# Weights read by rows, idle transposes paced by VectorE, and the first half's four chunks in a row

## The diff under test

The weights of Q, K and V are read in chunks of 128 consecutive rows of the array in memory, 256 KB each, where before one transfer took for each partition 4 KB (Q) or 8 KB (K and V) of its own. With that a partition of a chunk holds other channels than before. The normalised tiles are therefore written with their columns interleaved, and the LayerNorm scale and bias are loaded a second time in that order, by eight transfers of 128 single values each, issued by ScalarE ahead of the old one. The 12 idle transposes at the start and the one behind the first tiles become 24: 12, then 2, 3, 2 and 3, each after a step of VectorE's statistics on tiles 0 and 1, and 2 behind the transposes. All four chunks of the first half stand ahead of the transposes of tiles 2 and 3. The lists of the engines are put in another order in places; the core of the diff has the early ones.

```diff
@@ -69,7 +69,7 @@
 
 RAW_DVE = (2, 2)
 HALF = GT // 2
-FIRST_CHUNKS = 2
+FIRST_CHUNKS = 4
 
 
 LIN = 4
@@ -116,7 +116,9 @@
         minus_half = sb("minus_half", [P, TILES])
         spare = sb("spare", [P, 1])
         cols = sb("cols", [P, 6 * KC + FC])
-        ln1_g, ln1_b, bq, bk, ln2_g, ln2_b = (cols[:, i * KC:(i + 1) * KC] for i in range(6))
+        ln1_cols = sb("ln1_cols", [P, 2 * KC])
+        ln1_g, ln1_b = ln1_cols[:, 0:KC], ln1_cols[:, KC:2 * KC]
+        bq, bk, ln2_g, ln2_b = (cols[:, i * KC:(i + 1) * KC] for i in range(2, 6))
         b1_cols = cols[:, 6 * KC:]
         stats, moments = sb("stats", [P, 2, NT, 6]), sb("moments", [P, 2, NT, 2])
         var_eps, rstd = sb("var_eps", [P, 2, NT]), sb("rstd", [P, 2, NT])
@@ -227,7 +229,7 @@
 
         x_loaded = [sem(f"x{t}_loaded") for t in range(NT)]
         wq_split = [sem(f"wq{c}_split") for c in range(KC)]
-        wq_loaded, w_loaded = [sem(f"wq{c}_loaded") for c in range(2)], [None] + [sem(f"w{c}_loaded") for c in "kvo"]
+        wq_loaded, ln1_cols_loaded, w_loaded = [sem(f"wq{c}_loaded") for c in range(KC)], sem("ln1_cols_loaded"), [None] + [sem(f"w{c}_loaded") for c in "kvo"]
         w_hi_done = [sem(f"w{c}_hi_done") for c in "qkvo"]
         w_split = [None] + [sem(f"w{c}_split") for c in "kvo"]
         mask_loaded, cols_loaded, bv_loaded, bo_loaded, b2_loaded = (
@@ -272,6 +274,12 @@
 
         @block.sync
         def _(sp):
+
+
+            def load_rows(i, c, loaded):
+                rows = wqkvo[i].rearrange("p c h -> (p c) h")
+                sp.dma_start(w_raw[i][:, c], rows[c * P:(c + 1) * P]).then_inc(loaded, 16)
+
             def load_w1(n):
 
                 if n == 1:
@@ -290,15 +298,20 @@
                     sp.wait_ge(tile_done[NT - 1], n - 1)
                 sp.dma_start(w2_raw[n % 2][:, :, :], w2[n]).then_inc(w2_loaded[n % 2], 16)
 
-            for half in range(2):
-                for t in range(2 * half, 2 * half + 2):
-                    sp.dma_start(x[:, t, :], x_tiles[t]).then_inc(x_loaded[t], 16)
-                chunks = slice(2 * half, 2 * half + 2)
-                sp.dma_start(w_raw[0][:, chunks], wqkvo[0][:, chunks]).then_inc(wq_loaded[half], 16)
-            sp.dma_start(w_raw[1][:, :, :], wqkvo[1]).then_inc(w_loaded[1], 16)
+            sp.dma_start(x[:, 0, :], x_tiles[0]).then_inc(x_loaded[0], 16)
+            sp.dma_start(x[:, 1, :], x_tiles[1]).then_inc(x_loaded[1], 16)
+            load_rows(0, 0, wq_loaded[0])
+            load_rows(0, 1, wq_loaded[1])
+            sp.dma_start(x[:, 2, :], x_tiles[2]).then_inc(x_loaded[2], 16)
+            sp.dma_start(x[:, 3, :], x_tiles[3]).then_inc(x_loaded[3], 16)
+            load_rows(0, 2, wq_loaded[2])
+            load_rows(0, 3, wq_loaded[3])
+            for c in range(KC):
+                load_rows(1, c, w_loaded[1])
             for t in range(TILES, NT):
                 sp.dma_start(x[:, t, :], x_tiles[t]).then_inc(x_loaded[t], 16)
-            sp.dma_start(w_raw[2][:, :, :], wqkvo[2]).then_inc(w_loaded[2], 16)
+            for c in range(KC):
+                load_rows(2, c, w_loaded[2])
             sp.dma_start(bv_all[:, :], rows_dram[0].partition_broadcast(P)).then_inc(bv_loaded, 16)
             sp.dma_start(bo_all[:, :], rows_dram[1].partition_broadcast(P)).then_inc(bo_loaded, 16)
             sp.dma_start(mask[:, :, :], adj).then_inc(mask_loaded, 16)
@@ -420,42 +433,42 @@
             rstd_of(0, 1, 2, 2)
             wq_lo_of(1)
             rstd_of(0, 2, 4, 3)
+            fill_neg(0)
             weight_lo(1, slice(0, KC // 2))
             rstd_of(0, TILES, NT, TILES)
-            fill_neg(0)
             weight_lo(3, slice(0, KC))
             bias_x(0)
             bias_x(1)
             fill_neg(1)
...
@@ -479,19 +492,25 @@
 
         @block.scalar
         def _(act):
+            for g in range(2):
+                for c in range(KC):
+                    act.dma_start(ln1_cols[c:P:KC, g * KC:(g + 1) * KC],
+                                  cols_dram[:, g * KC + c].rearrange("(j p) -> p j", j=KC),
+                                  allow_slow_non_contiguous=True).then_inc(ln1_cols_loaded, 16)
             act.dma_start(cols[:, :], cols_dram).then_inc(cols_loaded, 16)
 
             def wq_hi_of(c):
-                act.wait_ge(wq_loaded[c // 2], 16)
+                act.wait_ge(wq_loaded[c], 16)
                 act.activation(w_hi[0][:, c, :], w_raw[0][:, c], ACT.Copy).then_inc(w_hi_done[0], 1)
 
             def weight_hi(i):
-                act.wait_ge(w_loaded[i], 16)
+                act.wait_ge(w_loaded[i], 16 * (KC if i < 3 else 1))
                 act.activation(w_hi[i][:, :, :], w_raw[i][:, :, :], ACT.Copy).then_inc(w_hi_done[i], 1)
 
             def first_hi(half, k):
                 tokens = slice(half * HALF, (half + 1) * HALF)
                 if half == 0 and k == 0:
+                    act.wait_ge(ln1_cols_loaded, 32 * KC)
                     act.wait_ge(cols_loaded, 16)
                 act.wait_ge(t_done, KC * half + k + 1)
                 act.activation(nxT_hi[0][:, k, tokens], first_t[k][:, tokens], ACT.Identity, scale=ln1_g[:, k:k + 1],
@@ -607,54 +626,54 @@
 
             act.wait_ge(filled, 2)
             act.activation(spare[:, :], minus_half[:, 0:1], ACT.Copy)
+            wq_hi_of(0)
+            wq_hi_of(1)
             first_hi(0, 0)
-            wq_hi_of(0)
             first_hi(0, 1)
-            wq_hi_of(1)
             first_hi(0, 2)
-            first_hi(0, 3)
+            wq_hi_of(2)
             first_raw(0, 2)
             first_raw(0, 3)
-            wq_hi_of(2)
             wq_hi_of(3)
+            first_hi(0, 3)
             first_hi(1, 0)
             first_hi(1, 1)
+            first_hi(1, 2)
             first_raw(1, 2)
-            first_hi(1, 2)
             first_hi(1, 3)
             first_raw(1, 3)
             weight_hi(1)
+            weight_hi(2)
             take_q(0, 0)
-            weight_hi(2)
             take_q(0, 1)
             take_q(0, 2)
+            weight_hi(3)
+            take_k(0, 0)
             affine(0, nxT_hi, nx_hi_done)
-            weight_hi(3)
-            take_q(0, 3)
             affine(0, nxT_raw, nx_done)
-            take_k(0, 0)
-            take_k(0, 1)
             affine(1, nxT_hi, nx_hi_done)
             affine(1, nxT_raw, nx_done)
+            take_q(0, 3)
+            take_k(0, 1)
+            take_k(0, 2)
             affine(2, nxT_hi, nx_hi_done)
             affine(2, nxT_raw, nx_done)
             affine(3, nxT_hi, nx_hi_done)
             affine(3, nxT_raw, nx_done)
-            take_k(0, 2)
             take_k(0, 3)
             exponent(0, 0)
             take_probT(0, 0)
             w2_hi_of(0)
+            w2_hi_of(1)
             exponent(0, 1)
             take_q(1, 0)
             take_q(1, 1)
-            take_k(1, 0)
...
@@ -745,13 +764,15 @@
 
             def ln_norm(t):
                 dve.wait_ge(rstd_done[0], 1 + min(t, 2) + (t >= TILES))
-                dve.tensor_scalar(z1[t // TILES][:, t % TILES, :], x[:, t, :], moments[:, 0, t, 0:1], rstd[:, 0, t:t + 1],
+                by_rows = z1[t // TILES][:, t % TILES, :].rearrange("n (p c) -> n p c", c=KC)
+                dve.tensor_scalar(by_rows, x[:, t, :].rearrange("n (c p) -> n p c", c=KC), moments[:, 0, t, 0:1], rstd[:, 0, t:t + 1],
                                   ALU.subtract, ALU.mult).then_inc(zn_done[0], 1)
 
             def nx_raw(half, k):
 
                 tokens = slice(half * HALF, (half + 1) * HALF)
                 if half == 0 and k == 0:
+                    dve.wait_ge(ln1_cols_loaded, 32 * KC)
                     dve.wait_ge(cols_loaded, 16)
                 dve.wait_ge(nx_hi_done, KC * half + k + 1)
                 dve.tensor_scalar(nxT_raw[0][:, k, tokens], first_t[k][:, tokens], ln1_g[:, k:k + 1], ln1_b[:, k:k + 1],
@@ -910,35 +931,35 @@
             ln_eps(1, 2)
             ln_norm(0)
             ln_norm(1)
+            wq_lo_of(0)
             nx_raw(0, 0)
-            wq_lo_of(0)
+            nx_raw(0, 1)
             first_lo(0, 0)
+            first_lo(0, 1)
             ln_stats(2)
+            wq_lo_of(2)
             ln_stats(3)
             ln_aggr(2)
             ln_aggr(3)
-            nx_raw(0, 1)
+            first_lo(0, 2)
             ln_eps(2, 4)
-            first_lo(0, 1)
-            first_lo(0, 2)
+            wq_lo_of(3)
+            first_lo(0, 3)
             ln_norm(2)
             ln_norm(3)
-            wq_lo_of(2)
-            wq_lo_of(3)
             nx_raw(1, 0)
+            first_lo(1, 0)
             nx_raw(1, 1)
-            first_lo(0, 3)
-            first_lo(1, 0)
             first_lo(1, 1)
             first_lo(1, 2)
             first_lo(1, 3)
             ln_stats(4)
             ln_stats(5)
             ln_stats(6)
+            ln_stats(7)
             ln_aggr(4)
             ln_aggr(5)
             ln_aggr(6)
-            ln_stats(7)
             ln_aggr(7)
             weight_lo(1, slice(KC // 2, KC))
```

(68 more changed lines are left out.)

## The program it belongs to

```python
nx = layernorm(x, ln1_g, ln1_b)                      # x: (128, 64, 512)
q, k, v = (nx @ W + b for W, b in ((Wq, bq), (Wk, bk), (Wv, bv)))   # 8 heads of 64
scores = where(adj_mask, q @ k.T / sqrt(64), -1e9)   # within a graph
x = x + (softmax(scores) @ v) @ Wo + bo
nx = layernorm(x, ln2_g, ln2_b)
out = x + gelu(nx @ W1 + b1) @ W2 + b2               # W1: 512 x 2048
```

## Baseline

| what | value |
|---|---|
| time, median of 3 | 293.48 us (292.9 to 293.65) |
| profiled execution | 293.44 us, span of the slowest core (core 2) 292.1 us |
| TensorE (PE) busy | 280.7 us, 96% of the span |
| VectorE, ScalarE, GpSimd busy | 158.9, 144.0, 131.3 us |
| granted TensorE clock, core 2: 5 to 10 us, 10 to 14 us, 14 to 16 us, then on | 0.81, 0.50, 0.76, 1.00 |
| core 2: span, mean granted clock | 292.1 us, 0.987 |
| core 4 | 290.6 us, 0.988 |
| core 5 | 291.7 us, 1.000 |
| the other five cores | 290.1 to 291.6 us, 0.997 to 1.000 |

### Its profile

One profiled execution on the slowest core, in us unless ns is written; L12 is line 12 of the kernel. 1 busy time (PEld: TensorE's weight loads), 2 busy tenths in 40 slices (PEclk: granted clock), 3 DMA queues, 4 the chain that ended last, 5 costly groups with the idle time before them and its releaser, 6 DMA issues.

```text
span 292.1 us, 5242 instructions; the slowest of 8 cores (290.1 to 292.1 us)
## 1 busy us (share of the span) xinstructions
PE 280.7 (96%) x1785; PEld 233.4 (80%) x1785; DVE 158.9 (54%) x227; ACT 144.0 (49%) x223; POOL 131.3 (45%) x103
## 2 busy tenths in 40 slices
PE   3899999999999799999999999999999999999994
PEld 3799888888888688878888888888888888888884
DVE  2798597844528999667636244153242342432463
ACT  2664941753551377677746363464354354542400
POOL 1315551195705105754596914736556358153000
PEclk9599999999999999999999999999999999999999
DMA  5997000400021000000204003003021030020034
GB/s 115 332 307 266 3 0 2 144 2 2 0 52 60 2 0 2 3 0 1 72 2 144 0 2 144 1 3 143 0 69 78 0 145 0 2 73 0 2 114 174
DMA packets 6218, 17.99 MB, mean 62 GB/s; under 512 B 816, under 2 KB 1200, under 8 KB 5808
## 3 DMA queue, kind: packets, MB, share of 16 engines
q1 hardware_dynamic: 6048, 17.63, 18.0%
q10 hardware_dynamic: 144, 0.02, 0.0%
HBM read 15.55 MB, written 2.10 MB: 60 GB/s over the span
## 4 chain that ended last, share of the span: by engine, by line
PE 89%; DMA 3%; DVE 2%; issue 2%; POOL 1%; ACT 1%; DVEq 0%; ACTq 0%; POOLq 0%; SPq 0%
PE lin L89 8%; PE lin L91 8%; PE lin L90 7%; PE ps_out L89 5%; PE ps_r L89 5%; PE ps_r L90 5%; PE ps_r L91 5%; PE ps_out L90 5%; PE ps_out L91 5%; PE ps_x L89 5%; PE ps_x L91 5%; PE ps_x L90 5%; PE ps_z L91 3%; PE ps_z L90 3%; PE ps_z L89 3%; PE lin L1096 2%
## 5 line engine op out<-in xcount | busy, mean ns | idle before, releaser
L876 DVE TENSOR_TENSOR x<-ps_r,x 128x512 f32<-128x512 f32 x30 | 20.8, 692 | 57.8 <-PE ps_r L91 57.8
L406 POOL TENSOR_TENSOR w_lo<-w_lo_raw,w_hi 128x1024 fp32r<-128x1024 f32 x7 | 17.0, 2426 | 33.2 <-ACT w_hi L555 33.2
L584 ACT ACTIVATE snaps<-ps_x 128x512 f32<-128x512 f32 x21 | 12.5, 598 | 37.9 <-PE ps_x L91 37.9
L866 DVE TENSOR_TENSOR h_lo<-h_lo_raw,h_hi 128x512 fp32r<-128x512 f32 x32 | 24.1, 759 | 12.6 <-ACT h_hi L606 12.5
L599 ACT ACTIVATE h_lo_raw<-h_lo_raw,cols 128x512 f32<-128x512 f32 x21 | 15.2, 723 | 22.0 <-DVE h_lo_raw L861 22.0
L89 PE MATMUL ps_out<-w_hi,h_lo 128*128 128x512 f32 x64 | 25.0, 390 | 0.3 <-DVE h_lo L866 0.3
L91 PE MATMUL ps_out<-w_hi,h_hi 128*128 128x512 f32 x64 | 24.9, 389 | 0.0
L90 PE MATMUL ps_out<-w_lo,h_hi 128*128 128x512 f32 x64 | 24.9, 389 | 0.0
L89 PE MATMUL ps_r<-w_hi,h_lo 128*128 128x512 f32 x60 | 23.5, 391 | 0.0
L90 PE MATMUL ps_r<-w_lo,h_hi 128*128 128x512 f32 x60 | 23.4, 390 | 0.0
L91 PE MATMUL ps_r<-w_hi,h_hi 128*128 128x512 f32 x60 | 23.4, 389 | 0.0
(11 more groups left out here) (189 smaller groups left out, 771.5 us busy)
## 6 DMA issues: line engine op xcount, KB each, us to landing
w_lo_raw<-in_w SPq DMA_DIRECT2D x16, 512.0 KB, 4.2
x<-in_x SPq DMA_DIRECT2D x8, 256.0 KB, 9.5
out<-x SPq DMA_DIRECT2D x7, 256.0 KB, 2.1
wq_lo_raw<-in_wqkvo SPq DMA_DIRECT2D x2, 512.0 KB, 8.6
wk_lo_raw<-in_wqkvo SPq DMA_DIRECT2D x1, 1024.0 KB, 11.2
wv_lo_raw<-in_wqkvo SPq DMA_DIRECT2D x1, 1024.0 KB, 13.9
wo_lo_raw<-in_wqkvo SPq DMA_DIRECT2D x1, 1024.0 KB, 16.5
bv_all<-in_rows SPq DMA_DIRECT2D x1, 256.0 KB, 13.9
```

What stands on the lines that cost most here:

```text
L406: pool.tensor_tensor(w1_lo[n % 2][:, 4:8], w1_raw[n % 2][:, 4:8], w1_hi[n % 2][:, 4:8].bitcast(F32), ALU.subtract).then_inc(w1s_split, 1)
L584: act.activation(snaps[:, j], ps_x[:, :], ACT.Copy).then_inc(snap_done[j], 1)
L866: dve.tensor_tensor(lo, raw, hi.bitcast(F32), ALU.subtract).then_inc(h_split[c], 1)
L876: dve.tensor_tensor(x[:, tile], acc_bank(n, tile), x[:, tile], ALU.add).then_inc(acc_added, 1)
```

## A guess before measuring

TensorE, busy for 96% of the span, was taken as the bound; 2.0 us less TensorE and a 0.5 us earlier start would almost all be lost to VectorE, level with it there, giving 293.2 us, range 291.9 to 294.8.

## Measured

The edit cost 5.7% of the run time.

| | before | after |
|---|---|---|
| time, median of 4 | 293.33 us (292.9 to 293.65) | 310.1 us (309.53 to 310.78) |
| profiled execution: span of the slowest core | 292.1 us (core 2) | 308.5 us (core 0) |
| spans of all cores | 290.1 to 292.1 us | 305.8 to 308.5 us |
| TensorE busy | 280.7 us | 286.1 us |

The changed kernel is slower by a ratio of 1.0574 (95% interval 1.0548 to 1.0599), 16.8 us. Each of the eight cores is longer, by 15.0 to 18.1 us. From 46 to 285 us TensorE of core 0 is busy for 237.6 us, and for 238.6 us in the kernel before, so the loss lies ahead of that.

What follows compares the result with a forecast made beforehand.

Steps and rivals of the forecast that it cites:

- the scattered load of the columns: LayerNorm columns at the start: 1,024 packets of 4 bytes at 14 ns, 0.9 us of every DMA engine beside x's first tile.
- the slower side: At the start: the scattered column load with ScalarE's eight extra issues gives 294.6 us; chance of slower 0.28.
- The eight issues: ScalarE's queue at the start: eight extra issues, counted with the 0.9 us of DMA time towards 294.6 us.
- the gain on TensorE: First 25.4 us: six query groups at full clock, 2.0 us less, and some 0.5 us earlier start; almost none reaches the end.
- VectorE's half of the split of Wk: Before the key units: ends at 24.84 us, 0.5 us before TensorE comes to it; TensorE waits until about 25.4 us as before.
- the first `nx_raw` of tiles 2 and 3: VectorE, after twelve groups, transposes and ScalarE: starts at 9.9 + 7.9 = 17.8 us in place of 17.23.
- the half microsecond that it expected to gain: Start of the first query matmul: all four chunks in a row let it start some 0.5 us earlier.
- The idle transposes: First six query groups: they fill the pause in which the clock fell; 2.9 us against 4.9, 2.0 us less TensorE.
- The table of the cores: Kernel before: core 4, with core 2's clock, is 1.5 us faster; core 5 at full clock only 0.4 us faster than core 2.

## Review

### Why the prediction was wrong

The changed kernel took 310.1 us (309.53 to 310.78) where 293.2 us were forecast, with a range of 291.9 to 294.8. The main cause is that the columns of LayerNorm, its scale and bias, come late. ScalarE issues eight scattered transfers of 128 values ahead of the old column transfer, 0.62 to 1.40 us each, so that one is issued at 7.26 us in place of 1.06, and then needs 8.75 us to land beside the weights, in place of 3.8. The first use of the columns moves from 9.46 to 16.15 us. With the columns in one transfer at the head, and all else of the change kept, the median span of cores 0 to 3, one die, is 294.6 us in place of 307.2.

**The step that failed** was the price of the scattered load of the columns, and with it the slower side. It was put as traffic: 14 ns for each of 1,024 packets, 0.9 us of every DMA engine beside the first tile of x, 294.6 us at worst. No packet delayed x: its statistics start at 3.80 us, earlier than before. The price is the issue and the place in the queues. The eight issues were named in the prediction, but as a small addition, not as the time at which the old transfer is issued, and its landing time was not asked at all. Two runs tell the two apart. With one column transfer and no scattered one, but issued at 6.0 to 6.6 us, it took 6.7 to 7.7 us to land, and the kernel took 310.14 us beside 296.82 for the kernel before on the same chip, 13.3 of the 16.8 us. With all 1,024 packets behind the columns, where nobody reads them, it took 299.47 us there. Each of these is one execution. The page "DMA: Bandwidth & Descriptors" of the Trainium skill, in the section "Queues, rings and completion order", states that a transfer's semaphore increment lands only after every earlier write of the same DMA engine, across its queues. The 8.75 us agree with such a wait behind the weights' writes, but no run here separates it from plain sharing of the engines.

**A second cost was not in the sum at all.** Once everything is 7 us late, VectorE's normalisation of tiles 4 to 7 meets GpSimd's split of Wo. In the list of the kernel before, ScalarE rounds Wo only after its first `nx_hi` of tiles 4 to 7, so the split could not run beside their normalisation; the change put the rounding ahead of it. No run put that one line back. One normalisation then takes 4.97 us in place of 0.86, two more 1.67 us each, and the four 8.87 us in place of 2.43. TensorE waits, and its granted clock is 0.59 from 42 to 50 us. Holding GpSimd's split until the tiles were normalised, with the columns still late, made the four take 3.12 us and the span 300.5 us in place of 307.2. With the normalised tiles written at unit stride, not interleaved, the long one still took 4.85 us. The page "SBUF — State Buffer" of the Trainium skill, in the section "Who interferes with whom", states that VectorE and GpSimd share a pair of SBUF ports under an exclusive lock, which `tensor_scalar` can need in its two-port mode, and that the one that comes second is blocked for the whole of the other's instruction. The trace agrees: the normalisation that started 0.24 us after GpSimd's 4.75 us took 4.97 us and ended some 0.5 us after it.

How the loss splits is less sure, as it depends on the chip and on the order of the steps. Told as what each kernel's cores 0 to 3 span above the kernel before as it was measured beside it, the changed kernel has 16.2 us (one profile of each), the one with GpSimd held 7.4, and the one with one column transfer about 1.5, with GpSimd held or not. Taken in that order the collision is 8.8 us (6.7 by the plain spans, 307.2 - 300.5), the late columns 5.9, and the rest of the change 1.5. Taken the other way, early columns remove 14.7 us and holding GpSimd nothing more: the collision happens only because the columns are late.

**That the gain on TensorE would not reach the end was right, and even too hopeful.** The prediction said that VectorE's half of the split of Wk, ending at 24.84 us, sets when the key units start, and that the first `nx_raw` of tiles 2 and 3 would start at 17.8 us in place of 17.23. With one column transfer and GpSimd held, core 0 runs its query groups behind the first one at 0.63 to 0.70 us, the full-clock pace, and VectorE is late all the same. Its timeline, beside that of core 0 of the kernel before:

```profile
15.67 1.95 DVE L763 TENSOR_SCALAR qT<-x,moments,rstd 128x512 f32<-128x512 f32 x2 [0.33 <-POOL rstd L346]
18.83 0.54 DVE L772 TENSOR_SCALAR nx_lo_raw<-ps_scores,cols 128x256 f32<-128x256 f32 x1 [1.22 <-ACT nx_hi L511]
...
24.15 2.29 DVE L782 TENSOR_TENSOR wk_lo<-wk_lo_raw,wk_hi 128x1024 fp32r<-128x1024 f32 x1
```

```profile
14.67 1.00 DVE L748 TENSOR_SCALAR qT<-x,moments,rstd 128x512 f32<-128x512 f32 x2 [0.33 <-POOL rstd L333]
...
16.89 1.04 DVE L757 TENSOR_SCALAR nx_lo_raw<-ps_scores,cols 128x256 f32<-128x256 f32 x2
...
22.50 1.99 DVE L767 TENSOR_TENSOR wk_lo<-wk_lo_raw,wk_hi 128x1024 fp32r<-128x1024 f32 x1
```

The split of Wk ends at 26.44 us, on that core before at 24.49, 1.95 us later; TensorE waits 1.5 us and starts the key units at 26.59 us in place of 25.03. The span is 293.0 us in place of 290.4 on another chip. Two normalisations take 1.95 us in place of 1.00 (the strides, for which the prediction kept the old 0.55 us each, and GpSimd beside them), VectorE waits 1.22 us for `nx_hi` behind the four chunks, and its split takes 2.29 us in place of 1.99. How these three share the loss was not tried. The forecast of 17.8 us for `nx_raw` also began its count at 9.9 us, though the half microsecond that it expected to gain turns 10.87 into 10.4; here the first query matmul starts at 10.31 us and `nx_raw` 8.5 us later, where 7.9 were counted.

**What was right of the clock.** The idle transposes did hold the clock on most cores. In the changed kernel the first transposes of the tiles took 0.41 to 0.58 us a pair on six of the eight cores, before on two, the others 0.66. But TensorE then waited 7.6 us for the columns, and its granted clock was 0.60 from 10 to 15 us and 0.50 from 15 to 20. With the columns in one early transfer, the first six query groups of seven cores took 0.63 to 0.71 us each, where all cores before had begun at 1.19 to 1.20 us. The kernel was still not faster: its cores 0 to 3 span 1.5 us more than the kernel before on the same chip.

The table of the cores was weaker evidence than the prediction made of it. Core 5 was taken as a core at full clock that gained only 0.4 us on core 2. Its record of the granted clock reads 1.00, but the timeline of that core in the kernel before shows all six groups at the pace of the low clock, as slow as the first ones of core 2:

```profile
11.12 1.19 PE L1090 MATMUL lin<-nx_hi,wq_hi 128*128 128x256 f32 x4 [1.74 <-ACT wq_hi L486]
...
15.52 1.05 PE L1100 MATMUL lin<-nx_lo,wq_hi 128*128 128x256 f32 x4
```

With one column transfer, core 0 has these instead, and TensorE waits for VectorE's split of Wk at the key units:

```profile
10.81 0.71 PE L1104 MATMUL lin<-nx_hi,wq_hi 128*128 128x256 f32 x4 [0.37 <-ACT nx_hi L510]
...
27.47 0.47 PE L89 MATMUL lin<-nx_hi,wk_lo 128*128 128x512 f32 x1 [1.52 <-DVE wk_lo L781]
```

So the comparison of cores 2 and 5 said nothing of what the full clock is worth; that the gain stops at VectorE was right for the reason given by VectorE's rows.

### What to carry to other kernels

Put the transfer that the first dependent step waits for at the head of its queue, and price a small transfer by when its last issue leaves and by how long a transfer issued at that moment takes to land, not by its bytes or packets. When a change moves one engine's work later than the loads that feed another, list which long instructions of GpSimd now lie beside VectorE's critical ones: one delay can bring a second of the same size. A faster TensorE at the start was worth nothing here, as VectorE's split set the start of the next stage. Before taking a core's granted clock as its pace, compare how long its like matmuls took.

### What the runs showed that was not expected

A transfer of 20 KB, the columns of LayerNorm, landed in 3.8 us when issued at 1.06 us and in 8.75 us when issued at 7.26 us, with the weights' transfers around it. The issue of 128 single values to 32 partitions held ScalarE's queue for 0.62 us as a rule and 1.40 us once, as against 0.41 us for 128 rows of 40 values. A normalisation of 128x512 took 0.55 us at unit stride and about 0.85 us reading with a step of 128 elements in groups of four, and 4.85 to 4.97 us in either form when it met a GpSimd instruction of 4.5 to 4.75 us. A core whose granted clock read 1.00 all the same ran four matmuls in 1.05 us, where four such take 0.64 us at full pace.
